# Gelu experts: VectorE rounds every second high part and subtracts every fourth low part

**Profiler page.** The page is one execution under the profiler, slowest core; times in us unless marked ns, Lnnn a source line. Parts: engine busy times, 40 slices in busy tenths (PEclk is TensorE's granted clock), DMA queues, the critical chain, the costliest instruction groups (busy, mean ns, idle before and its releaser), DMA issues. The chain is left out here.

```text
span 2376.3 us, 22013 instructions
## 1 busy us (share of the span) xinstructions
PE 1577.7 (66%) x7264; PEld 1139.7 (48%) x7264; DVE 1578.6 (66%) x2616; ACT 1153.6 (49%) x2007; POOL 469.9 (20%) x346
## 2 busy tenths in 40 slices
PE   2789577417769956823775976672487697667158
PEld 1378356314437745622434865451353585445034
DVE  5579676685358866777436977577643696756954
ACT  2157364465326635545622745446470374644646
POOL 3110004213320000501513000051060200014106
PEclk9789797657778979856876988885687698877568
DMA  7231000102122200010213020010021402001010
GB/s 294 69 79 50 39 1 0 54 0 85 41 55 53 86 1 1 8 46 9 76 41 92 18 84 1 1 53 1 9 76 41 101 12 82 1 1 54 0 54 36
DMA packets 34290, 107.09 MB, mean 45 GB/s; under 512 B 8714, under 2 KB 17228, under 8 KB 30685
## 3 DMA queue, kind: packets, MB, share of 16 engines
q1 hardware_dynamic: 33824, 105.10, 13.9%
q10 hardware_dynamic: 333, 0.39, 0.1%
HBM read 71.73 MB, written 9.31 MB: 34 GB/s over the span
## 5 line engine op out<-in xcount | busy, mean ns | idle before, releaser
L631 DVE TENSOR_TENSOR probsT<-ring,probsT 128x512 fp32r<-128x512 f32 (+3 forms) x512 | 324.3, 638 | 114.7 <-ACT probsT L625 113.5
L625 ACT ACTIVATE probsT<-ring 128x512 fp32r<-128x512 f32 (+3 forms) x512 | 285.7, 558 | 199.0 <-PE ring L604 197.2
L604 PE MATMUL ring<-columns_sb,probs 128*128 128x128 f32 x1856 | 306.4, 286 | 85.8 <-ACT probs L1235 43.6
L731 POOL TENSOR_TENSOR probsT<-probs,probsT 128x512 fp32r<-128x512 f32 x224 | 290.6, 1298 | 216.3 <-ACT probsT L1081 200.2
L604 PEld LDWEIGHTS ring<-columns_sb,probs 128*128 128x128 f32 x1856 | 228.5, 146 | 172.0 <-DVE probsT L631 48.2
L1094 ACT ACTIVATE probs<-scores,nmax 128x1024 f32<-128x1024 f32 (+7 forms) x256 | 236.7, 925 | 76.2 <-DVE nmax L1312 75.7
L1312 DVE TENSOR_REDUCE nmax<-scores 128x1 f32<-128x1024 f32 (+7 forms) x256 | 252.5, 988 | 15.0 <-PE scores L942 8.4
L737 POOL TENSOR_TENSOR st<-st,exponents 128x8 f32<-128x8 f32 (+1 forms) x24 | 49.5, 2063 | 1052.7 <-DVE st L1306 913.1
L613 PE MATMUL context<-probsT,v_pad 128*128 128x512 f32 x448 | 198.3, 443 | 0.0
L1081 ACT ACTIVATE probsT<-probs 128x512 fp32r<-128x512 f32 x224 | 141.5, 632 | 94.8 <-PE context L978 54.2
L616 PE MATMUL context<-probsT,v_pad 128*128 128x512 f32 x448 | 168.9, 378 | 0.7 <-DVE probsT L631 0.7
(11 more groups left out here) (336 smaller groups left out, 3595.8 us busy)
## 6 DMA issues: line engine op xcount, KB each, us to landing
gate_a<-in_gateT SPq DMA_DIRECT2D x5, 3072.0 KB, 10.7
region<-kept_m_hi SPq DMA_DIRECT2D x4, 2304.0 KB, 11.6
region<-kept_e_hi SPq DMA_DIRECT2D x4, 2048.0 KB, 9.4
region<-kept_m_lo SPq DMA_DIRECT2D x4, 1536.0 KB, 6.5
cosb<-in_gateT SPq DMA_DIRECT2D x5, 1024.0 KB, 12.5
q_late<-q SPq DMA_DIRECT2D x16, 256.0 KB, 4.1
region<-kept_e_lo SPq DMA_DIRECT2D x4, 1024.0 KB, 4.8
region<-region SPq DMA_DIRECT2D x12, 256.0 KB, 4.5
```

The costliest lines, as they stand in the source:

```text
L604: ins = nc.tensor.transpose(R[k % 2][:, chunk(a)], probs[:, x % 2, a, chunk(j)], ident[:])
L625: nc.scalar.activation(probsT[:, 0, m % SPLIT, w:HALF], R[k % 2][:, w:HALF], ACT.Copy)\
L631: nc.vector.tensor_tensor(probsT[:, 1, m % SPLIT, w:HALF], R[k % 2][:, w:HALF], f(probsT[:, 0, m % SPLIT, w:HALF]), ALU.subtract).then_inc ...
L731: nc.gpsimd.tensor_tensor(probsT[:, 1, n % SPLIT, :], hidden[:, n % 3, :], f(probsT[:, 0, n % SPLIT, :]), ALU.subtract)\
```

**Starting point.**

| what | value |
|---|---|
| median of three runs | 2388.27 us (2384.78 to 2390.47) |
| the profiled execution's own time | 2378.09 us |
| its span | 2376.3 us |
| PE (TensorE) busy | 1577.7 us, 66% |
| DVE (VectorE) busy | 1578.6 us, 66% |
| ACT (ScalarE) busy | 1153.6 us, 49% |
| POOL (GpSimd) busy | 469.9 us, 20% |
| last stage E: first L731 to last | 2320.41 us to the end of 26 that start at 2332.02 and take 36.95 |
| Gelu, L1256, stage E | x128, median 672 ns |

**Reference program.**

```python
def _L1_ffn_ref(x, Wg, bg, W1, b1, W2, b2):
    gate_logits = xf @ Wg + bg
    top_w, top_i = jax.lax.top_k(gate_logits, TOP_K)
    top_w = jax.nn.softmax(top_w, axis=-1)
    w_dense = jnp.sum(jax.nn.one_hot(top_i, E, dtype=xf.dtype) * top_w[..., None], axis=1)
    out = jnp.zeros_like(xf)
    for e in range(E):
        h = jax.nn.gelu(xf @ W1[e] + b1[e], approximate=False)
        out = out + w_dense[:, e:e + 1] * (h @ W2[e] + b2[e])
```

**Change tried.** For odd n of stage E the rounding is a `tensor_copy` on VectorE, right behind its multiplication, and for n % 4 == 3 the subtraction follows there too. The waits of the other engines look at one semaphore for VectorE's parts and one for the others. The parts, their types and their buffers stay. Stage M keeps its assignment. Two more names are cleared and handed on before the loop, for the new semaphores.

```diff
--- before.py
+++ after.py
@@ -345,6 +345,30 @@
 
             return sum(2 if n in BY_POOL else 1 for n in APART_ORDER[:APART_ORDER.index(m) + 1])
 
+        def hi_by_vector(name, n):
+
+            return name == "E" and n % 2 == 1
+
+        def lo_by_vector(name, n):
+
+            return name == "E" and n % 4 == 3
+
+        def wait_hi(engine, name, n):
+
+            of_vector = hi_by_vector(name, n)
+            engine.wait_ge(sem(f"{name}_hi_v" if of_vector else f"{name}_hi"),
+                           sum(hi_by_vector(name, m) == of_vector for m in range(n + 1)))
+
+        def lo_until(name, n):
+
+            of_vector = sum(lo_by_vector(name, m) for m in range(n))
+            return of_vector, n - of_vector
+
+        def wait_lo(engine, name, n):
+
+            of_vector = lo_by_vector(name, n)
+            engine.wait_ge(sem(f"{name}_lo_v" if of_vector else f"{name}_lo"), lo_until(name, n + 1)[0 if of_vector else 1])
+
         def half(j):
             return slice(j * HALF, (j + 1) * HALF)
 
@@ -526,7 +550,7 @@
                 nc.gpsimd.sem_clear(range(spare_sems[-1].num, spare_sems[-1].num + 1))
             nc.all_engine_barrier()
 
-        start_again(["weights_hi", "weights_lo", "weights_loaded", "posw_ready", "tables_hi", "kept_gelu"])
+        start_again(["made", "qk_lo_made", "weights_hi", "weights_lo", "weights_loaded", "posw_ready", "tables_hi", "kept_gelu"])
 
         class Attend:
 
@@ -723,9 +747,11 @@
                     def hidden_lo(name, rounds):
 
                         for n in range(rounds):
-                            pool.wait_ge(sem(f"{name}_hi"), n + 1)
-                            if n:
-                                pool.wait_ge(sem(f"{name}_lo"), n)
+                            if lo_by_vector(name, n):
+                                continue
+                            wait_hi(pool, name, n)
+                            if lo_until(name, n)[1]:
+                                pool.wait_ge(sem(f"{name}_lo"), lo_until(name, n)[1])
                             if n >= SPLIT:
                                 pool.wait_ge(sem(f"{name}_down"), n - SPLIT + 1)
                             nc.gpsimd.tensor_tensor(probsT[:, 1, n % SPLIT, :], hidden[:, n % 3, :],
@@ -970,7 +996,7 @@
                     def down(name, m, per_half, weights):
 
                         j, q = m // per_half, m % per_half
-                        pe.wait_ge(sem(f"{name}_lo"), m + 1)
+                        wait_lo(pe, name, m)
                         mm(C[j][:], weights[:, q, :], probsT[:, 0, m % SPLIT, :], start=(q == 0), stop=False,
                            skip_group_check=True)
                         if name == "E" and q == 0:
@@ -1178,6 +1204,8 @@
                             copy(gate_stack[0:E, half(j)], C[j][0:E, :]).then_inc(sem(f"{name}_gates_hi"), 1)
 
                     def hidden_hi(name, n):
+                        if hi_by_vector(name, n):
+                            return
                         act.wait_ge(sem(f"{name}_hidden"), n + 1)
                         if n >= SPLIT:
                             act.wait_ge(sem(f"{name}_down"), n - SPLIT + 1)
@@ -1375,7 +1403,9 @@
 
                     def hidden_free(name, n):
                         if n >= 3:
-                            dve.wait_ge(sem(f"{name}_lo"), n - 2)
+                            wait_lo(dve, name, n - 3)
+                            if n >= 4:
+                                wait_lo(dve, name, n - 4)
 
                     def experts_sum(name):
                         for j in range(2):
@@ -1728,6 +1758,15 @@
                         hidden_free("E", n)
                         v.tensor_tensor(hidden[:, n % 3, :], activated[:, n % 3, :], R[n // 2 % 2][:], ALU.mult)\
                             .then_inc(sem("E_hidden"), 1)
+                        if hi_by_vector("E", n):
+                            dve.wait_ge(sem("E_hidden"), n + 1)
+                            if n >= SPLIT:
+                                dve.wait_ge(sem("E_down"), n - SPLIT + 1)
+                            v.tensor_copy(probsT[:, 0, n % SPLIT, :], hidden[:, n % 3, :]).then_inc(sem("E_hi_v"), 1)
+                        if lo_by_vector("E", n):
+                            wait_hi(dve, "E", n)
+                            v.tensor_tensor(probsT[:, 1, n % SPLIT, :], hidden[:, n % 3, :], f(probsT[:, 0, n % SPLIT, :]),
+                                            ALU.subtract).then_inc(sem("E_lo_v"), 1)
                     experts_sum("E").then_inc(sem("result"), 1)
```

**Predicted.** GpSimd bounds the Gelu stage at full clock, after the change a chain through VectorE: 5.68 - 4.85 = 0.83 us saved in four rounds, over 26 groups 21.6 us, giving 2366 us, range 2354 to 2382 us.

**Outcome.** The kernel now needs 0.68% more time.

With the change the kernel takes 2403.27 us (median of 8 runs, 2396.39 to 2406.28) against 2386.53 us before (8 runs, 2374.46 to 2394.08): a ratio of 1.0068, 95% interval 1.0045 to 1.0092. It is slower by 16.7 us. The profiled execution took 2406.28 us, with a span of 2404.4 us.

The account below looks back on a forecast made before the run.

Parts of the forecast that it names:

- What bounded the rounds: Gelu stage at full clock: GpSimd, one subtraction every 1.42 us without a gap, while VectorE and ScalarE idle for long.
- What became the new chain: Four rounds: four VectorE instructions, ScalarE's rounding and GpSimd's subtraction in order, 4.7 us, with hand-offs about 4.85 us.
- the size of VectorE's instructions: Third round's multiplication, rounding, subtraction and the next multiplication on VectorE: 0.69 us each, the copy as an upper bound.
- the sign of the forecast: Whole kernel: faster, chance 0.86; the same 0.08; slower 0.06.
- The rival that was priced: Odd rounds: VectorE's copy waits for TensorE's product, stalling the next multiplication; 8 us more, 2396 us; slower had chance 0.06.
- GpSimd might be slowed by VectorE: GpSimd's subtractions: VectorE's extra traffic slows them, acting like the priced rival; no size; slower had chance 0.06.
- The gain: Rounds at GpSimd's pitch, 26 of 32 a pass: 0.83 us saved in four rounds, 26 groups in four passes, 21.6 us.
- a half clock of ten microseconds or so: First ten microseconds or so of the rounds: TensorE is busy all the time and the change brings little.

**Why the prediction was wrong.**

The forecast was 2366 us, 22 us less; the kernel took 2403.27 us, 17 us more.

- **What bounded the rounds: right.** GpSimd's subtractions followed each other every 1.43 us at the full clock (the forecast divided 14.18 us by ten subtractions for 1.42; the stretch holds nine steps and one duration of 1.29 us), and VectorE was idle for long.
- **What became the new chain: right in its links, wrong above all in one term.** The forecast said that VectorE's work in the fourth round (multiplication, rounding, subtraction) and the next multiplication would stand ahead of GpSimd's next group, with each instruction of VectorE at no more than 0.69 us: about 4.85 us for four rounds. The group took 6.19 us. The failed step is the size of VectorE's instructions, above all of the subtraction. In one steady group (between the starts of GpSimd's groups at 594.43 and 600.63 us of the profiled execution) the chain lost, against the forecast, 0.97 us on VectorE's subtraction (1.66 for 0.69), 0.16 us on GpSimd's own (1.45 for 1.29, with a copy of VectorE's beside it), 0.10 us on the copy (0.79 for 0.69) and about 0.12 us on hand-offs. VectorE's subtraction took 1.64 to 1.67 us in 23 of 32 cases, each time ending 0.55 us after the end of GpSimd's subtraction beside it; in the 9 cases with GpSimd idle it took 0.69 us. VectorE's copy within SBUF behaves likewise: where it came up during GpSimd's subtraction it took 0.56 to 1.54 us and ended 0.28 us after it; where it began just ahead of one, or in the last 0.15 us of one, it kept its 0.43 us. The 0.69 us came from the multiplication, which reads one input from PSUM and did not slow down beside GpSimd; it was no model for an instruction with both inputs in SBUF.
- **The main cause.** VectorE's subtraction from SBUF is blocked until GpSimd's running subtraction ends, and in VectorE's order it holds back the multiplication that GpSimd's next group needs. The engines that were to share the work take turns: 4.31 us of GpSimd, 0.55 us for the subtraction, 0.63 us until the multiplication is done, 0.63 us of rounding and 0.08 us of hand-off are the 6.2 us of a group, against 5.7 us before. With the same work in the same order but the product of that round left in PSUM, the subtraction took 0.69 us throughout, groups 5.1 and 5.6 us in turn, and the kernel 2380.66 us, 22.6 us less than with the change as made. With the product in PSUM and the copies within SBUF replaced by a second multiplication, groups took 4.98 us, near the 4.85 of the forecast, and the kernel 2374.51 us. With the operands as in the change and the subtraction merely issued behind the next multiplication, it took 2368.40 us (four runs), groups 4.88 us.
- **The rule behind it.** The Trainium skill says in "SBUF — State Buffer", section "Who interferes with whom", that a VectorE instruction with two SBUF inputs contends with a GpSimd instruction that reads SBUF, that a VectorE copy in a 2-port mode contends as well, that whichever of the two issues first holds the shared ports and the other blocks fully, and that an instruction with at most one SBUF input outside these modes does not contend. The trace agrees: 1.66 us against 0.69 us for the subtraction, 0.69 us for the multiplication beside GpSimd; and a copy that began 0.12 us ahead of GpSimd's subtraction took its 0.43 us, and the subtraction 1.45 instead of 1.29 us. The 0.97 us that VectorE's subtraction lost would by itself have turned the sign of the forecast: 4.85 + 0.97 = 5.82 us for four rounds against its 5.68 us for the kernel before.
- **The rival that was priced was the wrong one.** It let VectorE's rounding wait in order for TensorE's product, in every odd round, and gave 2396 us; the trace of the change shows no such wait in the steady groups. With the roundings alone on VectorE the kernel took 2388.76 us, ratio 1.0015 (0.9996 to 1.0033), no difference that is clear; with the subtractions alone 2390.88 us, ratio 1.0025 (1.0009 to 1.0042), and groups of 6.02 us though GpSimd had a quarter less to do. These two totals add up to 6.5 us of the 16.7; how often the clock came late in those runs is not shown, and the rest stays open. The forecast also named, without a price, that GpSimd might be slowed by VectorE: that came true in small, 0.17 us in four rounds.
- **The gain was also counted too often.** The forecast took 26 rounds of each pass at GpSimd's pitch with 0.83 us saved in four. Even where VectorE is not blocked, the group at the change of the token half takes 6.1 us (before, a group of 6.9 us was made up for by one of 4.5 us behind it), and the first two groups, where the clock comes late, gain nothing (7.7 and 6.5 us against 7.6 and 6.0 before). So with groups of 4.98 us a pass gained 2.6 to 2.7 us, like with like in the clock, and the kernel 9 to 12 us, not 22.
- **The clock had a share that the forecast left out.** It took a half clock of ten microseconds or so for every pass from the last pass alone. In the profiled execution before, three of four passes of the stage reached 2.4 GHz about 4 us after their first multiplication, the fourth after 10.9 us, at a price of 2.8 us. After the change all four were late, and each had one more stretch of 3.4 us at a granted clock of 0.50 in mid-stage, behind 20.5 us at full clock in which TensorE was busy for 17.5 us. Against the one late pass before, a pass with the change costs 3.5 us more (49.5 us for 46.0), 14 of the 16.7 us in four; what the clock does in the timed runs no profile shows, so the other 3 us stay open. That the late clock has to do with the change is likely and not shown: in one profiled execution of each kernel it was late in 14 of 16 passes of the four kernels with both parts on VectorE, and in 2 of 12 passes of the kernel before and the two with one part alone.

**What to carry to other kernels.**

Before work goes from GpSimd to an idle VectorE that must run beside it, look at where the operands lie: take the duration from an instruction of the same operand places beside a busy GpSimd, not from one of the same size. If the instruction has two SBUF inputs, leave one in PSUM, or issue it behind everything that GpSimd waits for. Here the second cost nothing: the same instructions in another order turned 2403 us into 2368 us.

**What the runs showed of the hardware.**

- VectorE's 128x512 subtraction with both inputs in SBUF did not finish beside GpSimd's 128x512 subtraction: where it came up during one (23 of 32 cases) it ended 0.55 us after GpSimd's end, and took 1.64 to 1.67 us instead of 0.69 us. In the kernel with the subtractions alone it came up later, took 1.33 to 1.45 us in most cases, and ended 0.55 to 0.61 us after GpSimd's end: the end moves with GpSimd's, not with its own start. With one input in PSUM it took 0.69 us in 32 of 32 cases, some of them wholly inside GpSimd's.
- VectorE's copy from SBUF to SBUF took 0.43 us alone and up to 1.54 us when it came up during GpSimd's subtraction, ending 0.28 us after it. One that began 0.12 us ahead of GpSimd's was not stretched. From PSUM the copy took 0.69 us and was not stretched. The faster form is the one that can be blocked.
- GpSimd lost less than VectorE: three of its subtractions took 4.31 us with a copy of VectorE's among them against 4.11 to 4.14 us without one (the kernel with the subtractions alone).
